# Experts stage of a fused vision block: spreads as 32x32 products, half units, and a later place for one half's bias products

**Profiler page.** One profiled execution on the slowest core, in us unless ns is written; L12 is line 12 of the kernel. 1 busy time (PEld: TensorE's weight loads), 2 busy tenths in 40 slices (PEclk: granted clock), 3 DMA queues, 4 the chain that ended last, 5 costly groups with the idle time before them and its releaser, 6 DMA issues. The chain is left out here.

```text
span 766.5 us, 14111 instructions
## 1 busy us (share of the span) xinstructions
PE 656.9 (86%) x5598; PEld 404.1 (53%) x5598; DVE 625.5 (82%) x678; ACT 393.1 (51%) x617; POOL 465.5 (61%) x229
## 2 busy tenths in 40 slices
PE   7899779977699898998998999988988887796795
PEld 4797436654255554565555555655555544452242
DVE  3366984333968999999999999999999999968764
ACT  3132236656647765567776657675657654312000
POOL 2000000000379999999999999999999999950000
PEclk9999999988689999999999999999999999997577
DMA  9400000000669998788787787787877987810001
GB/s 356 205 3 3 2 2 1 1 1 2 161 152 231 242 227 208 197 200 203 189 213 201 200 213 191 201 200 197 221 203 194 224 203 189 211 49 1 2 19 45
DMA packets 35491, 110.45 MB, mean 144 GB/s; under 512 B 6816, under 2 KB 8992, under 8 KB 35040
## 3 DMA queue, kind: packets, MB, share of 16 engines
q1 hardware_dynamic: 35200, 108.71, 54.3%
q0 software_dynamic: 224, 0.83, 0.3%
HBM read 105.97 MB, written 3.54 MB: 143 GB/s over the span
## 5 line engine op out<-in xcount | busy, mean ns | idle before, releaser
L608 POOL TENSOR_TENSOR ring<-ring,big 128x1152 f32<-128x1152 f32 x74 | 194.0, 2631 | 7.8 <-DVE ring L1020 5.4
L194 PE MATMUL banks<-ring,main_params 128*128 128x288 f32 x592 | 175.1, 423 | 0.6 <-POOL ring L608 0.6
L601 POOL TENSOR_TENSOR ring<-big 128x576 f32<-128x576 f32 x37 | 52.2, 1412 | 200.5 <-DMA big<-bc_rows 200.5
L1007 DVE TENSOR_TENSOR banks<-banks,big 128x576 f32<-128x576 f32 x192 | 140.8, 746 | 16.5 <-PE banks L1364 16.1
L608 POOL TENSOR_TENSOR big<-big 128x1152 f32<-128x1152 f32 x54 | 141.7, 2632 | 5.2 <-DVE big L1020 4.6
L194 PE MATMUL banks<-big,main_params 128*128 128x288 f32 x496 | 143.0, 420 | 0.5 <-DVE ring L1014 0.3
L194 PEld LDWEIGHTS banks<-ring,main_params 128*128 128x128 f32 x592 | 104.7, 191 | 37.9 <-issue 6.3
L1363 PE MATMUL banks<-big,selectors 96*128 96x512 bf16 x192 | 70.4, 385 | 40.6 <-DVE ring L1020 19.6
L194 PEld LDWEIGHTS banks<-big,main_params 128*128 128x128 f32 x496 | 87.9, 190 | 31.5 <-issue 5.2
L773 ACT ACTIVATE big<-big,small 128x576 f32<-128x576 f32 x116 | 87.7, 764 | 9.6 <-DVE ring L1020 4.3
L1020 DVE TENSOR_TENSOR_SCAN ring<-big,banks 128x576 f32<-128x576 f32 x67 | 88.8, 1342 | 1.6
(11 more groups left out here) (192 smaller groups left out, 949.5 us busy)
## 6 DMA issues: line engine op xcount, KB each, us to landing
big<-bc_rows SPq DMA_DIRECT2D x256, 288.0 KB, 4.5
big<-bc_rows SPq DMA_DIRECT2D x128, 144.0 KB, 4.4
big<-toeplitz_in SPq DMA_DIRECT2D x1, 3584.0 KB, 24.8
big<-toeplitz_in SPq DMA_DIRECT2D x1, 2560.0 KB, 15.7
bc_rows<-big SPq DMA_DIRECT2D x16, 144.0 KB, 2.5
big<-toeplitz_in SPq DMA_DIRECT2D x1, 1536.0 KB, 10.4
residual<-x_in SPq DMA_DIRECT2D x2, 576.0 KB, 5.9
out<-big SPq DMA_DIRECT2D x16, 72.0 KB, 1.8
```

The costliest lines, as they stand in the source:

```text
L194: last = nc.tensor.matmul(PS[rows, 2 * p + a, 0:HALF], lhsT, rhs[:, bass.ds(at + a * HALF, HALF)], start=start, stop=stop, skip_group_chec ...
L601: nc.gpsimd.tensor_tensor(SLOT[n % SLOTS], BT[m % 3], DTX[n // DS % 2], ALU.mult).then_inc(u_pool, 1)
L608: nc.gpsimd.tensor_tensor(slots, slots, CT[k % 5], ALU.mult).then_inc(weighted, 1)
L1007: nc.vector.tensor_tensor(u, u, DTX[n // DS % 2], ALU.mult).then_inc(u_dve, 1)
```

**Starting point.**

| What | Value |
|---|---|
| time of the kernel, median of 3 runs | 769.25 us (766.36 to 770.19) |
| the profiled execution's own time | 768.34 us |
| its span in the profile | 766.5 us |
| TensorE (PE) busy over the span | 656.9 us, 86% |
| VectorE (DVE) busy over the span | 625.5 us, 82% |
| first spread on the chain of waits | starts at 714.72 us |
| L1450 spreads, 128 matmul records, 690 to 767 us | 22.5 us busy, mean 638 ns |
| L407 expert products, 512 records, 690 to 767 us | 16.9 us busy, mean 564 ns |
| L1467 bias products, 16 records, 690 to 767 us | 4.9 us busy, mean 450 ns |
| L1111 multiplies on VectorE, 32, 690 to 767 us | 22.7 us busy, mean 750 ns |

**Computes.**

```python
def _L1_ffn_ref(x, router_w, router_b, expert_w, expert_b):
    B, N, D, C, E, K = (8, 2048, 32, 32, 8, 2)
    router_probs = jax.nn.softmax(x @ router_w + router_b, axis=-1)
    top_p, top_i = jax.lax.top_k(router_probs, K)
    top_p = top_p / jnp.sum(top_p, axis=-1, keepdims=True)
    expert_out = jnp.einsum('bnd,edc->bnec', x, expert_w) + expert_b
    gathered = jnp.take_along_axis(expert_out, top_i[..., None], axis=2)
    return jnp.einsum('bnk,bnkc->bnc', top_p, gathered)
...
t = t + _L1_ffn_ref(_ln_t(t), ...)
```

**Change tried.** Each spread of 32 rows by 128 columns becomes four products of 32 rows by 32 columns. `experts` is called for each half of a unit, and writes two of the four strips of 32 partitions in each of banks 4 to 7; it waits for its own half of the multiplies only, and `ex_mm` counts halves. The first half's bias products follow unit 7 instead of unit 4; those of the second half stay behind its unit 4 (k = 12). `sum_y` also waits for the bias products, by a new semaphore.

```diff
         summed_y, turned_y, stored = sem("summed_y"), sem("turned_y"), sem("stored")
+        biased = sem("biased")
...
                 if k >= 3:
-                    dve.wait_ge(ex_mm, k - 2)
+                    dve.wait_ge(ex_mm, 2 * (k - 3) + u + 1)
...
             def sum_y(a, v):
                 js = slice(2 * v, 2 * v + 2)
-                dve.wait_ge(ex_mm, EX * (a + 1))
+                dve.wait_ge(ex_mm, 2 * EX * (a + 1))
+                dve.wait_ge(biased, a + 1)
...
-                for g in (2 * u, 2 * u + 1):
-                    rows = slice(C * g, C * (g + 1))
-                    last = nc.tensor.matmul(PS[:, g, 0:HALF], epar("esel")[rows, e * 128:(e + 1) * 128],
-                                            WT[rows, a * HALF:(a + 1) * HALF], start=True, stop=True)
+                for j in range(J):
+                    for g in (2 * u, 2 * u + 1):
+                        rows = slice(C * g, C * (g + 1))
+                        last = nc.tensor.matmul(PS[C * j:C * (j + 1), g, 0:HALF],
+                                                epar("esel")[rows, e * 128 + C * j:e * 128 + C * (j + 1)],
+                                                WT[rows, a * HALF:(a + 1) * HALF], start=True, stop=True)
                 last.then_inc(w_spread, 1)

-            def experts(k):
+            def experts(k, u):
                 a, e = UNITS[k]
-                pe.wait_ge(weighed_x, 2 * k + 2)
-                if k == EX:
+                pe.wait_ge(weighed_x, 2 * k + u + 1)
+                if k == EX and u == 0:
                     pe.wait_ge(summed_y, 2)
-                xw = XW[k % 3]
-                last = strips(lambda r: 4 + r, lambda r: epar("ew")[:, e * C:(e + 1) * C],
-                              lambda rows, c: xw[rows, c * HALF:(c + 1) * HALF], e == 0, e == EX - 1)
+                for c in (2 * u, 2 * u + 1):
+                    for r in range(GROUPS):
+                        rows = slice(C * r, C * (r + 1))
+                        last = nc.tensor.matmul(PS[C * c:C * (c + 1), 4 + r, 0:HALF], epar("ew")[rows, e * C:(e + 1) * C],
+                                                XW[k % 3][rows, c * HALF:(c + 1) * HALF], start=e == 0,
+                                                stop=k == len(UNITS) - 1)
                 last.then_inc(ex_mm, 1)

             def biases(a):
                 pe.wait_ge(turned_b, 1)
                 for j in range(J):
-                    nc.tensor.matmul(PS[:, 4 + j, 0:HALF], epar("bj")[:, j * 128:(j + 1) * 128],
-                                     WB[:, a * HALF:(a + 1) * HALF], start=False, stop=False)
+                    last = nc.tensor.matmul(PS[:, 4 + j, 0:HALF], epar("bj")[:, j * 128:(j + 1) * 128],
+                                            WB[:, a * HALF:(a + 1) * HALF], start=False, stop=a == 0)
+                last.then_inc(biased, 1)
...
             for k in range(len(UNITS)):
-                if k + 1 < len(UNITS):
-                    for u in range(2):
+                for u in range(2):
+                    if k + 1 < len(UNITS):
                         spread_w(k + 1, u)
-                experts(k)
-                if k % EX == 4:
+                    experts(k, u)
+                if k in (EX - 1, EX + 4):
                     biases(k // EX)
```

**Predicted.** TensorE was taken to set the pace in the experts stage. Cheaper spreads (2.7 us) and half units (0.45 us) gave 3.2 us saved, or about 7 with the clock kept; weighted some 4.5; likeliest 765.5 us, range 759 to 769.5.

**Outcome.** The kernel needs nearly the same time, 0.46% less.

The changed kernel took 765.11 us (median of 20 runs, 762.02 to 768.16), the kernel before, timed beside it, 768.22 us (765.53 to 771.71). The ratio is 0.9954, 95% interval 0.9941 to 0.9968: 3.1 us less. The profiled execution took 763.45 us, its span is 761.7 us.

A forecast was written before the change was run, and what follows sets the result against it.

The forecast's parts named there:

- A unit's spreads cost 1.19 instead of 1.46 us at the low clock, 2.7 us over ten units: Experts stage on TensorE: 32x32 spreads priced like the 16 expert products, 0.27 us less a unit, all on the path.
- The case for a slower kernel: Twice the instructions keep spreads as dear, units 5 to 7 lose the clock, its later rise is wasted: 2 us slower, 771 us.
- The bias products raise the clock, chance 0.65: First half's bias products, moved to unit 7, raise TensorE's clock there: 2.0 us lost, 2.0 us won; 3.2 us saved overall.
- units 5 to 7 lose the clock: With the bias products moved later, three units take 2.4 instead of about 1.75 us, 2.0 us lost.
- Otherwise the clock rises by the length of unbroken work, and the shorter gap may hold it for the second half, about 7 us in all, chance 0.35: Rival on TensorE's clock: units 5 to 7 keep it, the second half may too, 3 to 4 us more; chance 0.35.
- Half units save 0.45 us at the end: Half the expert products run before a half's last multiply, saving about half of 0.93 us at the very end.
- two stories: Bias products raise the clock (0.65, 3.2 us saved) or length of unbroken work does (0.35, about 7 us saved).
- the class held likeliest: Whole kernel: faster by over 0.5%, chance 0.50; within 0.5% had 0.41, slower by over 0.5% had 0.09.

**Why the time came out as predicted, and which steps behind it failed.**

**The main cause.** The spreads in 32x32 products make the kernel faster, and they alone: put into the old kernel by themselves they gave 764.16 against 768.37 us (ratio 0.9932, 0.9909 to 0.9954), while the late bias products alone gave 768.97 us (1.0007), and the changed kernel without them 764.17 us (0.9957). In the traces most of what they bring comes by way of the granted clock, which rises some ten microseconds earlier and stays up. Spreads and expert products now have one shape, and TensorE no longer finishes one kind before it starts the other: with the 32x32 spreads alone the waits of the expert products' weight loads fell from 9.4 us (14 times) to 1.4 us (2 times). The Trainium skill, page "TensorEngine Tiling (Array Packing)", section "Key Properties", says that a change of tiling mode drains TensorE. The waits in this case's traces agree with that, 0.76 us of them before each block of expert products at the low clock.

**What the shape is worth at an equal clock.** Two units ran at the low clock from end to end, the first two: with the 32x32 spreads alone they took 2.13 and 2.36 us, in the kernel before 2.19 and 3.12 us. In the trace of the changed kernel, which has half units too, they took 2.13 and 3.07 us. At the high clock the shape saved nothing over the second half of the tokens: from the multiplies of unit 9 (of 16, counted from 0) to the last expert product it took 16.37 us with the 32x32 spreads alone and 16.27 us with 32x128 spreads and late bias products, whose trace also stayed at 1.00 there.

**The clock carries most of the microseconds.** In the three traces with 32x32 spreads the granted clock rose to 1.00 about 5 to 7 us after the first spread and stayed there until the products were done. With 32x128 spreads and whole units it rose 16.8 to 17.0 us after it, and in the kernel before it was 0.50 again from 741.8 to 752.0 us. From the first spread to the last expert product the trace of the kernel before has 44.3 us (714.72 to 759.04), that of the old kernel with 32x32 spreads 38.4 us (716.71 to 755.10). Of these 5.9 us, 4.9 lie in units that ran at different clocks (2.04 in units 3 to 5, 0.32 in the unit with the first bias products, 2.50 in units 10 to 13; units counted from 0) and only about 1.1 in units at equal clocks. Part of the 4.9 may belong to the shape too, as it shortened a unit at the low clock; how much was not separated. The medians of the two kernels differ by 4.2 us. Single traces vary, and one speaks against putting all on the clock: with only the bias products moved the clock stayed at 1.00 from 733.5 us to the last expert product and the stage took 41.6 instead of 44.3 us, but the median of ten executions was no better than before.

**"A unit's spreads cost 1.19 instead of 1.46 us at the low clock, 2.7 us over ten units": wrong in its mechanism.** A block of spreads by itself costs nearly the same: 1.28 us as 32x32 products, 1.34 us as 32x128. What shrinks is the gap between the kinds, and in the changed kernel there were no ten units at the low clock to save on: the clock was up by the fourth unit. The case for a slower kernel counted twice the instructions; a unit's spreads have four times as many records, 32 for 8, and cost no more.

**"The bias products raise the clock, chance 0.65": wrong.** With only the bias products moved, the clock rose at 733.5 us, 4.8 us before they began. In the kernel before it had risen inside the first of them, which was read as cause. The runs do not show that such products never raise it: in the two kernels with half units and two shapes it stayed at 0.50 from the first spread until 3 to 4 us into the first bias products. The kernels with 32x32 spreads did not need them. Nor did units 5 to 7 lose the clock, as this step had it: in the changed kernel it was 1.00 from 721.2 us on.

**"Otherwise the clock rises by the length of unbroken work, and the shorter gap may hold it for the second half, about 7 us in all, chance 0.35": nearer, but not the reason either.** The clock did stay up for the second half, also with the bias products back behind unit 4 (764.17 us), so their later place was not needed for it. But TensorE counts as busy without a break from 718 to 730 us in the kernel before, and from 722 to 744 us in the one with half units of 32x128 spreads, at 0.50 throughout; busy time in the profile did not tell when the clock would rise. And the clock rose ten microseconds earlier, which was not in the forecast.

**"Half units save 0.45 us at the end": mis-sized.** The last half of expert products takes 0.80 us and the whole took 0.93 us: 0.13 us saved, as 16 records last nearly as long as 32.

The forecast of 765.5 us against 765.11 us is thus near by luck: it is a mean of two stories, and the larger weight lay on the wrong one. Nor does it follow from its own sum, as 4.5 us off 769.25 us is 764.8 us. The gain, 0.46%, fell just short of the class held likeliest, over 0.5%.

**What stays open.** Why the clock rose earlier was not separated: in the first half of the tokens no run held the clock while the shape changed. Extra idle products ahead of the stage, meant to do that, left the kernel at 768.06 against 768.16 us, because the clock was back at 0.50 when the first spread began.

**What to carry to other kernels.**

Where two kinds of small products take turns on TensorE, give them the same tile shape, even if one of them then needs four times the instructions, and look at the idle time of the weight loads to see whether they overlap. Cut a step into halves only once the shapes agree: here half units with two shapes cost 31 us, and with one shape nothing (764.17 against 764.16 us). Before a gain is put down to a price per block, compare the granted clock of the two traces in the same units.

**What the runs showed of the hardware that was not expected.**

With two shapes taking turns, half the products of a block cost nearly the whole block: 1.14 us for 16 records and 1.19 us for 32 at the low clock, 0.64 and 0.70 us at the high one. The width of the odd shape mattered little: 1.26 us for half a spread of 32x128 products, 1.17 us as 32x64 products.

With half units and 32x128 spreads TensorE counted as busy for 22 of 22 us at the low clock without the clock rising. With half units and 32x64 spreads, also two shapes in turn, the clock held 1.00 from 746 to 772 us once it was up.
